# Opening of an attention kernel: row statistics by pairs of tiles, zero products on TensorE, a finer opening schedule and another load order

### What is the reference?

```python
xn = layernorm(x)                                  # x: (2, 1024, 512)
q, k, v = xn @ Wq + bq, xn @ Wk + bk, xn @ Wv + bv # 32 query heads, 8 key heads, D = 128
q, k = rope(q), rope(k)
probs = softmax(causal(q @ k.T / sqrt(128)))       # 4 query heads share a key head
attn = (probs @ v) @ Wo + bo
gate = softmax(xn @ W_gate.T); thr = sigmoid(xn @ W_thr.T + b_thr) / 8
w = relu(gate - thr); w = w / where(sum(w) == 0, 1, sum(w))
ffn = xn @ W_base.T + b_base + 2 * einsum('ner,ne,eor->no', xn @ A, w, B)
out = x + attn + ffn
```

### Which lines change?

The opening gets 96 steps of its own in place of 24, with all its tables written anew (the tables of the groups are changed too; three of them are shown). Statistics, roots and the step that turns them into scale and shift run by pairs of row tiles, five stages in place of three. `warm` issues products of the zeroed mask into banks of `ring` that the next projections overwrite: six behind the two query-row turns, ahead of the mask's turn, the first projection and all turns of key rows, and five ahead of the second projection. The loads are reordered: the query rows come before the identity matrix, and the first key rows before the first query weights. The turned mask moves to a bank of `ring`, and the last pairs of turned rows use other banks. The option to normalise key rows on VectorE is there but no tile uses it.

```diff
 EARLY = 3
 STEPS = 24
+FIRST_STEPS = 96
 RING = 3
...
-SCORE_AT = (0, 0, 3, 3, 5, 7, 11, 17)
+SCORE_AT = (0, 0, 1, 1, 4, 7, 12, 18)
...
-MAX_AT = (0, 0, 3, 3, 5, 10, 14, 15)
-NORM_AT = (1, 4, 5, 5, 11, 15, 15, 21)
+MAX_AT = (0, 1, 3, 4, 7, 10, 14, 18)
+NORM_AT = (6, 7, 7, 7, 12, 16, 18, 19)
...
-X_TURN_AT = (2, 6, 7, 9, 9, 9, 14, 15, 15, 16)
-FIRST_PROJ_AT = (6, 9, 10, 20)
-FIRST_V_AT = (18, 24)
-STATS_AT = (2, 5, 5, 6, 8, 8, 10, 11)
-X_LOW_AT = (0, 1, 13, 13, 13, 15, 18, 18, 21, 22)
-FIRST_CROSS_AT = (9, 17, 20, 22)
-FIRST_V_LOW_AT = (22, 24)
-X_NORM_AT = (3, 3, 4, 4, 6, 7, 10, 13)
-X_HIGH_AT = (0, 1, 3, 4, 4, 5, 12, 13, 14, 19)
-FIRST_HIGH_AT = (1, 2, 3, 5, 20, 21)
-FIRST_ROT_HIGH_AT = (5, 14, 19, 24)
-FIRST_V_HIGH_AT = (19, 21)
-VARIANCE_AT = (6, 14)
-FIRST_ROOT_AT = (2, 6)
-ROOT_AT = (6, 16)
-FIRST_LOW_AT = (0, 4, 2, 6, 10, 13)
-FIRST_ROTATE_AT = (4, 8, 10, 21)
-MASK_TURN_AT = 3
-MASK_COPY_AT = 4
-FIRST_ROT_LOW_AT = (6, 9, 10, 21)
+X_TURN_AT = (0, 0, 31, 42, 42, 43, 60, 66, 68, 69)
+FIRST_PROJ_AT = (22, 59, 65, 83)
+FIRST_V_AT = (70, 70)
+STATS_AT = (0, 0, 7, 16, 23, 25, 50, 55)
+X_LOW_AT = (0, 0, 55, 57, 57, 76, 81, 83, 83, 87)
+FIRST_CROSS_AT = (43, 79, 81, 96)
+FIRST_V_LOW_AT = (87, 97)
+X_NORM_AT = (13, 14, 17, 19, 38, 57, 63, 63)
+X_NORM_BY = (ACT_NORM, ACT_NORM, ACT_NORM, ACT_NORM, ACT_NORM, ACT_NORM, ACT_NORM, ACT_NORM)
+WARM_AT = (4, 46)
+WARM = (6, 5)
+X_HIGH_AT = (0, 2, 27, 28, 28, 35, 64, 64, 64, 65)
+FIRST_HIGH_AT = (12, 22, 16, 44, 67, 79)
+FIRST_ROT_HIGH_AT = (51, 69, 70, 87)
+FIRST_V_HIGH_AT = (69, 87)
+VARIANCE_AT = (6, 21, 43, 59)
+FIRST_ROOT_AT = (13, 13, 22, 40)
+ROOT_AT = (15, 40, 44, 77)
+FIRST_LOW_AT = (0, 14, 3, 21, 78, 84)
+FIRST_ROTATE_AT = (10, 23, 43, 94)
+MASK_TURN_AT = 20
+MASK_COPY_AT = 40
+FIRST_ROT_LOW_AT = (36, 52, 59, 94)
...
-    return [k for i, k in due(g, s, at) if i == -1]
+
+    now = s if g < 0 else FIRST_STEPS + g * STEPS + s
+    return [k for k, step in enumerate(at) if step == now]
+
+
+def steps_of(g):
+    return range(FIRST_STEPS if g < 0 else STEPS)
...
+    found = [("warm", n) for n in first(g, s, WARM_AT)]
+    found += [("turn", t) for t in first(g, s, X_TURN_AT)]
...
-STAGES = (slice(0, QT), slice(QT, QT + TC), slice(QT + TC, XT))
-FIRST_LOADS = (("ident", 0), ("xq", 0), ("xq", 1), ("mask", 0), ("wq0", 1), ("wq0", 0), ("x", 0),
-               ("x", 1), ("wk", 0), ("x", 2), ("bias", 0), ("qtable", 0), ("wq", 1), ("x", 3),
-               ("wv", 0), ("bthr", 0), ("table", 0), ("wv", 1), ("wk", 1), ("wq", 2),
-               ("table", 1))
+STAGES = tuple(slice(t, t + 2) for t in range(0, XT, 2))
+FIRST_LOADS = (("xq", 0), ("mask", 0), ("xq", 1), ("x", 0), ("ident", 0), ("wq0", 1), ("wq0", 0),
+               ("x", 1), ("x", 2), ("wq", 1), ("qtable", 0), ("bias", 0), ("x", 3), ("wk", 0),
+               ("bthr", 0), ("wq", 2), ("wv", 0), ("table", 0), ("wv", 1), ("table", 1),
+               ("wk", 1))
...
-        mask_turned = attended[:, 0:P]
+        mask_turned = ring[:, RING - 1, 0:P]
...
-            return (summed_out if t in (2, 3) or t >= 6 else scores)[:, t % 2, :]
+            return (summed_out if t in (2, 3, 6, 7) else scores)[:, t % 2, :]
...
             def first_root(n):
                 of = STAGES[n]
-                act.wait_ge(eps_ready, 1)
                 act.wait_ge(var_ready, n + 1)
+                if n == 0:
+                    act.wait_ge(eps_ready, 1)
+                else:
+                    act.wait_ge(rstd_ready, n)
                 act.activation(roots[:, 0, of], moments[:, of, 1], ACT.Ln, bias=eps[:, :])\
...
-                stage = next(n for n, of in enumerate(STAGES) if t < of.stop)
-                act.wait_ge(rstd_ready, stage + 1)
+                act.wait_ge(rstd_ready, t // 2 + 1)
                 act.activation(x_row(t), x_row(t), ACT.Identity, bias=rstd[:, 1, t:t + 1],
-                               scale=rstd[:, 0, t:t + 1]).then_inc(xn_ready, 1)
+                               scale=rstd[:, 0, t:t + 1]).then_inc(xn_ready[ACT_NORM], 1)
...
+                if u == 0:
+                    dve.wait_ge(mask_done, 1)
+                elif u == 2:
...
+                elif at == RING - 1:
+                    pe.wait_ge(mask_ready, 1)
...
             def turn(t):
                 if t < QT:
                     pe.wait_ge(xqn_ready, t + 1)
+                    if t == 0:
+                        pe.wait_ge(ident_in, 16)
                 else:
-                    pe.wait_ge(xn_ready, t - QT + 1)
-                if t >= 8:
-                    pe.wait_ge(x_lo, t - 1)
-                elif t >= 4:
+                    by = X_NORM_BY[t - QT]
+                    pe.wait_ge(xn_ready[by], X_NORM_BY[:t - QT + 1].count(by))
+                if t >= 4:
                     pe.wait_ge(x_lo, t - 3)
...
                 if t == 0:
                     pe.wait_ge(rot_lo, g * UNITS + 3)
+                if n == 0:
+                    pe.wait_ge(x_lo, XT)
...
+            def warm(n):
+                for _ in range(WARM[n]):
+                    pe.wait_ge(mask_zeroed, 1)
+                    pe.matmul(ring[:, n, :], mask[:, 0:P], mask[:, 0:CH], start=True, stop=True)
...
             def turn_mask():
                 pe.wait_ge(mask_moved, 1)
+                pe.wait_ge(ident_in, 16)
                 pe.matmul(mask_turned, mask_by_head, ident[:, :],
                           is_transpose=True).then_inc(mask_done, 1)
 
-            pe.wait_ge(ident_in, 16)
```

More of the change, by code:

```diff
@@ L56 @@
 HI, LO = 0, 1
+ACT_NORM, DVE_NORM = 0, 1
 LAST_WO = 2 * GROUPS + 2
-SCORE_AT = (0, 0, 3, 3, 5, 7, 11, 17)
[L62 to L66, removed]
-MAX_AT = (0, 0, 3, 3, 5, 10, 14, 15)
-NORM_AT = (1, 4, 5, 5, 11, 15, 15, 21)
[L70 to L88, removed]
+SCORE_AT = (0, 0, 1, 1, 4, 7, 12, 18)
+PROJ_AT = (1, 6, 10, 20)
+V_AT = (3, 14)
+TURN_AT = (10, 11, 19, 21, 23, 24, 24, 26, 29, 30)
+ATTEND_AT = (20, 20, 22, 24, 25, 26, 29, 31, 32, 32)
@@ new lines @@
+OUT_AT = (34, 43, 44, 44)
+MAX_AT = (0, 1, 3, 4, 7, 10, 14, 18)
+NORM_AT = (6, 7, 7, 7, 12, 16, 18, 19)
+CROSS_AT = (3, 10, 14, 20)
+V_LOW_AT = (8, 18)
+P_LOW_AT = (14, 14, 18, 20, 23, 25, 26, 30, 31, 33)
+CTX_LOW_AT = (23, 34)
+EXP_AT = (0, 0, 0, 3, 8, 13, 16, 17)
+V_HIGH_AT = (6, 16)
+P_HIGH_AT = (14, 15, 16, 19, 20, 23, 23, 26, 31, 32)
+CTX_HIGH_AT = (19, 32)
+ROT_HIGH_AT = (15, 15, 18, 21)
+WO_HIGH_AT = (17, 25, 35, 40)
+WQ_HIGH_AT = (5, 14)
+WK_HIGH_AT = (22,)
+WV_HIGH_AT = (18,)
+ROTATE_AT = (2, 4, 11, 22)
@@ L89 @@
+ROT_LOW_AT = (6, 9, 21, 24)
+WO_LOW_AT = (24, 27, 32, 33)
+WQ_LOW_AT = (2, 20)
 WK_LOW_AT = (22,)
[L90 to L94, removed]
+WV_LOW_AT = (22,)
+LOAD_WQ_AT = (5, 10)
+LOAD_WK_AT = (13,)
+LOAD_WV_AT = (21,)
 LOAD_RESIDUAL_AT = 6
-LOAD_WO_AT = (16, 16, 31, 34)
-X_TURN_AT = (2, 6, 7, 9, 9, 9, 14, 15, 15, 16)
-FIRST_PROJ_AT = (6, 9, 10, 20)
-FIRST_V_AT = (18, 24)
-STATS_AT = (2, 5, 5, 6, 8, 8, 10, 11)
-X_LOW_AT = (0, 1, 13, 13, 13, 15, 18, 18, 21, 22)
@@ L104 @@
-FIRST_CROSS_AT = (9, 17, 20, 22)
-FIRST_V_LOW_AT = (22, 24)
-X_NORM_AT = (3, 3, 4, 4, 6, 7, 10, 13)
-X_HIGH_AT = (0, 1, 3, 4, 4, 5, 12, 13, 14, 19)
-FIRST_HIGH_AT = (1, 2, 3, 5, 20, 21)
-FIRST_ROT_HIGH_AT = (5, 14, 19, 24)
-FIRST_V_HIGH_AT = (19, 21)
-VARIANCE_AT = (6, 14)
-FIRST_ROOT_AT = (2, 6)
-ROOT_AT = (6, 16)
-FIRST_LOW_AT = (0, 4, 2, 6, 10, 13)
-FIRST_ROTATE_AT = (4, 8, 10, 21)
-MASK_TURN_AT = 3
-MASK_COPY_AT = 4
-FIRST_ROT_LOW_AT = (6, 9, 10, 21)
+LOAD_WO_AT = (16, 22, 36, 38)
+X_TURN_AT = (0, 0, 31, 42, 42, 43, 60, 66, 68, 69)
@@ L163, in fill @@
 def fill(g, s):
-    found = [("turn", t) for t in first(g, s, X_TURN_AT)]
+    found = [("warm", n) for n in first(g, s, WARM_AT)]
+    found += [("turn", t) for t in first(g, s, X_TURN_AT)]
     found += [("proj", n) for n in first(g, s, FIRST_PROJ_AT)]
@@ L198, in ring_order @@
     for g in range(-1, GROUPS + 1):
-        for s in range(STEPS):
-            jobs += [u for u in fill(g, s) if u[0] not in ("turn", "base", "moe")]
+        for s in steps_of(g):
+            jobs += [u for u in fill(g, s) if u[0] not in ("warm", "turn", "base", "moe")]
             jobs += [("pt", c) for c in of_group(g, s, TURN_AT)]
@@ L294, in build @@
         rstd_ready = sem("rstd_ready")
-        xqn_ready, xn_ready = sem("xqn_ready"), sem("xn_ready")
+        xqn_ready, xn_ready = sem("xqn_ready"), [sem("xn_by_act"), sem("xn_by_dve")]
         x_turned = sem("x_turned")
@@ L729, in _ @@
                     for t in first(g, s, X_NORM_AT):
-                        x_norm(QT + t)
+                        if X_NORM_BY[t] == ACT_NORM:
+                            x_norm(QT + t)
                     for t in first(g, s, X_HIGH_AT):
@@ L796, in cross @@
                     dve.wait_ge(rot_lo, u - ROT + 1)
-                if u == 2:
+                if u == 0:
+                    dve.wait_ge(mask_done, 1)
+                elif u == 2:
                     dve.wait_ge(rotated, 1)
@@ L939, in root, with x_norm @@
                     .then_inc(rstd_ready, 1)
-            def xq_norm(t):
```

(17 more changed lines are left out.)

### What does the profiler show before the change?

The page is one execution under the profiler, slowest core; times in us unless marked ns, Lnnn a source line. Parts: engine busy times, 40 slices in busy tenths (PEclk is TensorE's granted clock), DMA queues, the critical chain, the costliest instruction groups (busy, mean ns, idle before and its releaser), DMA issues.

```text
span 361.3 us, 5907 instructions; the slowest of 8 cores (358.3 to 361.3 us)
## 1 busy us (share of the span) xinstructions
PE 338.5 (94%) x2113; PEld 303.8 (84%) x2113; DVE 275.5 (76%) x579; ACT 189.4 (52%) x372; POOL 202.9 (56%) x136
## 2 busy tenths in 40 slices
PE   0578999999999999999999999999999999998996
PEld 0567998898988998898989998898989898996784
DVE  2686688987987868777896888677887788678752
ACT  2376345565465545545645637454635556565450
POOL 0246847584394646863594538754684449745440
PEclk9989999999999999999999999999999999999999
DMA  7933314022122011241031011241050103721101
GB/s 171 321 106 97 114 55 145 2 91 76 39 87 90 31 58 23 96 146 60 0 117 59 31 59 58 66 141 58 0 175 32 59 3 87 204 89 29 58 2 58
DMA packets 12972, 28.84 MB, mean 80 GB/s; under 512 B 1552, under 2 KB 1808, under 8 KB 12944
## 3 DMA queue, kind: packets, MB, share of 16 engines
q1 hardware_dynamic: 12944, 28.47, 24.9%
HBM read 27.94 MB, written 0.52 MB: 79 GB/s over the span
## 4 chain that ended last, share of the span: by engine, by line
PE 89%; DVE 6%; ACT 2%; DMA 1%; issue 1%; POOL 0%; SPq 0%; ACTq 0%
PE ring L1011 39%; PE attended L1011 14%; PE scores L1011 13%; PE summed_out L1011 12%; PE ring L1097 8%; DMA wo_raw<-in_xq 1%; DVE crossed L820 1%; DVE gate L895 1%; DVE prob L846 1%; PE scores L1028 1%; ACT prob L675 1%; DVE rot L817 1%; PE summed_out L1028 1%; ACT xnT L613 0%; DVE gate L884 0%
## 5 line engine op out<-in xcount | busy, mean ns | idle before, releaser
L860 DVE TENSOR_TENSOR probT<-ring,probT 128x512 fp32r<-128x512 f32 (+1 forms) x80 | 49.9, 634 | 39.9 <-ACT probT L613 39.9
L560 POOL TENSOR_TENSOR rot<-rot,crossed 128x512 f32<-128x512 f32 x31 | 41.8, 1350 | 56.5 <-DVE crossed L820 56.5
L613 ACT ACTIVATE probT<-ring 128x512 fp32r<-128x512 f32 (+1 forms) x80 | 42.2, 547 | 57.6 <-PE ring L1097 57.6
L1011 PE MATMUL attended<-probT,v 128*128 128x512 f32 (+3 forms) x288 | 64.3, 354 | 0.0
L700 ACT ACTIVATE prob<-prob,row_max 128x128 f32<-128x128 f32 (+3 forms) x64 | 49.5, 774 | 25.3 <-DVE row_max L846 25.1
L1011 PE MATMUL scores<-kT,qT 128*128 128x512 f32 (+4 forms) x288 | 60.8, 346 | 2.1 <-DVE row_max L846 2.1
L1011 PEld LDWEIGHTS scores<-kT,qT 128*128 128x128 f32 x288 | 47.4, 189 | 7.6 <-DVE row_max L846 2.2
L531 POOL TENSOR_TENSOR wq_parts<-wq_raw,wq_parts 128x1024 fp32r<-128x1024 f32 x15 | 37.1, 2473 | 28.5 <-ACT wq_parts L613 28.5
L854 DVE TENSOR_SCALAR prob<-prob,row_inv 128x128 f32<-128x128 f32 (+3 forms) x64 | 49.1, 767 | 2.3
L1011 PE MATMUL ring<-xqT,wq_parts 128*128 128x256 f32 x360 | 48.3, 293 | 2.6 <-POOL wq_parts L538 2.6
L1011 PEld LDWEIGHTS attended<-probT,v 128*128 128x128 f32 x288 | 45.3, 189 | 6.2 <-DVE probT L860 2.1
(11 more groups left out here) (101 smaller groups left out, 408.5 us busy)
## 6 DMA issues: line engine op xcount, KB each, us to landing
wq_raw<-in_wq SPq DMA_DIRECT2D x14, 512.0 KB, 3.8
wo_raw<-in_wo SPq DMA_DIRECT2D x28, 256.0 KB, 2.7
prob<-in_x SPq DMA_DIRECT2D x4, 512.0 KB, 9.1
wk_raw<-in_wk SPq DMA_DIRECT2D x8, 256.0 KB, 3.2
wv_raw<-in_wv SPq DMA_DIRECT2D x4, 512.0 KB, 4.5
cos_sin<-in_tables SPq DMA_DIRECT2D x2, 512.0 KB, 9.6
wq_raw<-in_wbase SPq DMA_DIRECT2D x2, 512.0 KB, 4.0
wq_raw<-in_wo SPq DMA_DIRECT2D x2, 512.0 KB, 3.4
```

The source lines that it names most:

```text
L560: pool.tensor_tensor(rot[:, u % ROT, :], rot[:, u % ROT, :], crossed_row(u), ALU.add).then_inc(rotated, 1)
L613: return act.activation(to, source, ACT.Copy)
L860: dve.tensor_tensor(probT[:, c % PARTS, LO, 0:n], bank("pt", c)[:, 0:n], probT[:, c % PARTS, HI, 0:n].bitcast(f32), ALU.subtract)\
L1011: mm = pe.matmul(to, lhs[a], rhs[b], start=first and n == 0, stop=last and n == 2)
```

### How long did it take before?

| | us |
|---|---|
| median of 3 runs | 363.42 |
| the profiled execution's own time | 363.4 |
| span of its slowest core (core 5) | 361.3 |
| spans of cores 0, 2 (clock 0.995, as core 5) | 360.5, 360.8 |
| spans of cores 1, 3, 4, 6, 7 (clock 1.000) | 358.3, 358.4, 358.8, 359.2, 359.2 |
| TensorE busy in the span of core 5 | 338.5 (94%) |
| VectorE, ScalarE, GpSimd busy | 275.5, 189.4, 202.9 |
| TensorE's first instruction starts | 10.08 |

### What was expected?

The prediction took TensorE to bound the main loop and the slowest core's opening to count: 363.4 - 3.5 (opening) + 0.9 (VectorE's root passes) + 0 (main loop) = 360.8 us, range 358.3 to 363.2.

### Did it help?

Run time went up by 1.2%.

The time rose to 1.0118 of that before (95% interval 1.0104 to 1.0132), which is about 367.7 us (363.42 times 1.0118); its executions took 366.82 to 367.92 us.

A forecast was written before the change was run, and what follows sets the result against it.

The forecast's parts named there:

- The re-timed main loop: Main loop of the groups, with re-timed steps: claimed bound by TensorE before and after, so a change of 0.
- The first projection, at 5.46 us, would fall to 3.11 us: Opening, core 5: six zero products in a 2.65 us wait; at 3.11 us the projection ends up to 2.3 us sooner.
- The second projection would end near 26 us: Opening, core 5: its end near 26 us instead of 29.5, a gain of about 3.5 us.
- the wait of 2.07 us for the next row turns: Opening, ahead of the second pair of row turns: mostly goes, as roots by pairs deliver that pair some 1.5 us sooner.
- Later 0.9 us is given back: VectorE, busy 18.5 of 20 us from 50 to 70 us: two more root passes cost 0.9 us.
- A core that had not lost clock in the opening would gain under 1 us: Opening, core 1: gain under 1 us; it already finishes 3 us before core 5, so the others cap the gain.
- the late low parts held up the key projection: Slower case, opening: rows' late low parts on VectorE delay the key projection beyond the saving; about 365 us, chance 0.13.
- the re-timed groups added short waits: Slower case, second half: re-timed steps of every group add short waits; about 365 us, chance 0.13 for the whole case.

### Why was the prediction wrong?

**The main cause of the slower time.** The new step tables of the groups let a GpSimd instruction start just ahead of a VectorE one, in seven of the eight groups. VectorE scales a tile of probabilities in place (128x512 float32, both ends in SBUF) in 0.49 us when it is first; when GpSimd's subtraction of 1,024 columns, 2.40 us long, started 0.08 us sooner, the scaling took 2.60 us. Behind it in VectorE's list stood the low part of the values, and TensorE needed the bank that this frees: 1.2 us of waiting a group. Six groups took 40.90 us each in place of 39.48, 8.5 us in all. In the last group the same collision made TensorE wait 1.5 us. Moving one ScalarE copy by one place, so that the subtraction starts after the scaling, took the time from 366.8 to 357.2 us (one execution each); moving the scaling behind the values' low part, with the subtraction left in place, gave 359.5 us, 0.9895 of the kernel before. Either edit brings a group back to 39.5 us. Of the 1.42 us lost a group the trace marks 1.2 us as a wait; counted between starts, from the key projection to the turn behind it, 1.31 us are lost at this one place (4.06 us in place of 2.75 with the copy moved).

By the Trainium skill (SBUF — State Buffer, "Who interferes with whom"), VectorE's single-input copies and scalings in their two-port mode and any GpSimd instruction share one pair of ports, and "Whoever issues first gets the shared pair for the whole instruction; the other **fully blocks** (not throttle)". The rows agree: 0.49 us with VectorE first, 2.60 us with GpSimd first by 0.08 us, 0.62 us where only the end of the subtraction overlapped. It shows the other way round as well: behind a scaling that led by 0.18 us the subtraction took 2.58 us, and 2.40 where it was first. That it is this pair of ports that is held is the page's; the runs show only who waited, and for how long.

Point by point:

1. *The re-timed main loop is bound by TensorE before and after, so it adds nothing.* This is the step that failed. A loop in which TensorE never waits says only that every other engine is in time with the old tables, not by how much. The margin here was 0.18 us, the lead of the scaling over the subtraction before the change; the tables turned it into a lag of 0.08 us, and one held instruction cost VectorE 2.1 us. The hint stood in the profile before: beside GpSimd instructions, scalings of 768 and 896 columns took 1.47 and 1.52 us where free ones took 0.62 and 0.69 us, and one of 8 columns took 2.43 us, with a wait of 1.77 us of TensorE behind it.
2. *The first projection, at 5.46 us, would fall to 3.11 us behind zero products in a wait that was there anyway.* The size was right: 3.11 us. The six products end at 14.3 us, and the wait left behind them is 0.65 us. Without the zero products, and with the one copy moved, the first projection took 5.46 us again and the kernel 359.7 us, against 357.2 us in the one execution with them.
3. *The second projection would end near 26 us, 3.5 us sooner: the first one ends sooner, and the wait of 2.07 us for the next row turns mostly goes. Later 0.9 us is given back.* The end was forecast well, but it does not rest on the faster first projection. It ended at 25.6 us, with 1.00 us of that wait left; without the zero products, and with the copy moved, it ended at 25.3 us although the first projection took 5.46 us. The gain as a whole was put too small: the two waits for row turns that came later before (1.07 and 0.56 us) are gone, the first scores started 5.8 us sooner, and the first group gave back 0.2 us.
4. *A core that had not lost clock in the opening would gain under 1 us, which caps the gain.* Wrong: from the first row turn to the first scores the eight cores took 32.0 to 34.6 us before and 28.4 to 28.5 us after; the least gain of a core is 3.7 us. The changed opening did more than mend the slow core: it took out waits that all cores had. Without the zero products, and with the copy moved, the same stretch took 29.2 to 30.3 us, where it took 28.4 to 28.6 us with the copy moved alone; core by core the zero products are 0.7 to 1.9 us of it. The rest comes from the pairs, the order of the loads and the finer steps together; no run parts these.
5. *It would be slower if the late low parts held up the key projection and the re-timed groups added short waits, about 365 us.* The second half of this is what happened, with 1.2 us six times and 1.5 us once; the first was 0.18 us. It was priced well and given too small a chance, since the tables of the groups were set at 0 without a look at who overlaps whom in one group.

With old group tables under the new opening the kernel took 361.9 us, close to the 360.8 us forecast, but not for its reasons: the opening gained its 5.6 us, the first group lost 2.7 us, because the old tables did not suit an opening that ends sooner, and the last group of the slowest core lost 1.5 us, at a granted clock of 0.83 over 10 us. That these add up to nearly the forecast is luck. The new tables, with the one copy moved, keep the opening's gain: 357.2 us. So they were better than the old ones but for one collision, repeated in seven groups.

### What carries over to other kernels?

Before setting a re-timed schedule at zero, list one steady period of VectorE and GpSimd side by side and mark each float32 scaling or copy from SBUF to SBUF that starts within half a microsecond of a GpSimd instruction: a swap of the two costs up to the whole length of the GpSimd one. A group whose mean duration rises while its shapes stay the same (here 767 to 1054 ns) is the sign of it, and either side can be moved. Moving what releases the GpSimd instruction gave 357.2 us here; moving the scaling that suffered cured the groups as well but gave 359.5 us, since in the first group another scaling was then held. List the first and the last group too, for their neighbours in time are others. A faster opening should be timed together with the first group's tables, since what suited the old opening can give back half of the gain.

### What did the runs show of the hardware?

The group row of the scalings, before and then after (out<-in, count | busy, mean ns):

```profile
L854 DVE TENSOR_SCALAR prob<-prob,row_inv 128x128 f32<-128x128 f32 (+3 forms) x64 | 49.1, 767 | 2.3
```

```profile
L871 DVE TENSOR_SCALAR prob<-prob,row_inv 128x128 f32<-128x128 f32 (+3 forms) x64 | 67.5, 1054 | 2.3
```

A held instruction counts as busy, not idle: VectorE's busy time rose by 14.6 us with the same work, which is close to seven times the 2.1 us of one held scaling, and VectorE's own waits do not show it. With the copy moved it is back at 275.7 us. The held scaling got its turn between two GpSimd instructions that followed each other at once (the second, at 164.89 us, took 1.47 us where the same shape otherwise took 1.30), so here a queue of GpSimd work did not hold it longer than its first member.

The granted clock of the rows does not explain the first projection. Without zero products its 24 products took 5.46 us, and this window of that kernel lies within them:

```profile
16.00:18.00 2.00, 2.00 (x11) 2.00 (x11) 1.90 (x8) 1.39 (x5) 0.27 (x1) 1.00 0.88 297
```

It says 1.00, full speed, while a product takes 227 ns (5.46 us by 24), where the same products take 130 ns each (3.11 us by 24) behind zero products in the changed kernel. In the kernel before, the first projection on core 5 also took 5.46 us at a recorded 1.00; the half clock (0.50 from 25 to 27 us) shows in the rows only for the second projection and the end of the row turns ahead of it. So the durations show that the products ran faster with the six zero products just ahead of them; that this comes through the clock is likely from their size but not shown by the clock's own record.
